# Four graph layers in one kernel: the last chunk of both softmax stages in two pieces

## The chip, the cores and the metric

The kernel runs on one core of one Trainium2 chip. The metric is the device time of one execution in microseconds. Before the change it is 9201.39 us, the median of three runs (9200.03 to 9203.79).

## What is computed

Four graph layers follow each other on 12500 nodes with 64 features and 212500 edges; each adds its result to `x` and normalises it. The first layer is a sum over edges with degree factors, the third a plain sum, a product and a batch norm. The second and the fourth are attention layers, and these two the change touches. Cut to what matters:

```python
# layer 2
attn = a_src_node[src] + a_dst_node[dst] + edge_attr @ W_edge          # 4 heads
attn = where(attn >= 0, attn, 0.2 * attn)
attn = exp(attn - max_over_dst(attn)[dst]);  attn = attn / (sum_over_dst(attn)[dst] + 1e-8)
out  = sum_over_dst(h[src] * attn)
# layer 4
kv = msg_src[src] + msg_dst[dst];  w = mlp(edge_attr_64);  tp = kv * edge_weight * w
k, v = split(tp @ W_kv + b_kv)
alpha = softmax_over_dst(q[dst] . k);  out = sum_over_dst(v * alpha) @ W_proj + b_proj
```

## The kernel before, in words

The edges are sorted by destination. Each of 128 partitions holds 1664 consecutive edges (`COLS`), and an edge stage walks over them in 26 chunks of 64 columns (`CHUNKS`, `STEP`), numbered 0 to 25. A column is one edge in each partition. Per destination, sums and maxima are running sums along the columns: `tensor_tensor_scan` on VectorE with a factor that is 0 where a new destination begins. `scan` (L814) issues one such scan over 64 columns of one feature. The state of a chunk's last column is the initial value of the next chunk's scans. The running rows, 72 numbers each (64 sums, 4 denominators, 4 maxima), are stored to `run_softmax`. When all are there, `carry_phase` mends what crosses from one partition to the next, and the node phase gathers each destination's last row. A barrier of all engines stands between phases.

Stage two is `attention_phase` (L1168). GpSimd gathers one column of source rows with one indirect DMA (L1242). Of a chunk's 64 columns, one or two are gathered by SP and by ScalarE with single DMAs (`by_sp`, `by_act`); in chunk 25 GpSimd gathers 62. `rows` is a ring of four chunks. VectorE does, per chunk: the scans of `at`; a wait for all 64 columns (`s_rows`, `s_by_sp`, `s_by_act`); seven small operations and four maximum scans (L1274 to L1289), which end with `s_exp`; ScalarE's two exponentials (L1320, L1322); then `falls` (L1291), the product of the 64x64 rows by the weights (L1293), and 68 scans (`softmax_scans`), 64 of sums and 4 of denominators. `s_scan` then lets SP store 64 columns of `run` (L1220).

Stage four is `transformer_phase` (L1679). GpSimd gathers 63 columns of chunk 25 into one of two buffers of `rows` (L724, `gather_chunk`), one semaphore for each 16 columns (`PIECES = 4`). A chunk has eight groups of eight columns (`GROUPS`). For group n, TensorE turns the rows (`turned`, L1935 and L1938), VectorE multiplies by `weight` (L1833), TensorE makes `keys` and `values` (L1950), ScalarE reads the values into `run` (L1900), VectorE multiplies keys by queries (L1850). TensorE works in the order turn n, products n-1. Between these steps VectorE does the scans of the neighbours: in groups 0 to 3 the 68 sum scans of the chunk before (`sum_scans`), in groups 4 to 7 and a little later 132 scans of the next chunk's `at`. After group 7 come the sum over each head (L1854), the maxima, the exponential (L1908), and the product of values and weights (L1876). The last chunk has no successor. Its 68 sum scans stand alone behind everything (L1880 to L1885), and then comes its store (L1756).

Of the kernel before, what the change touches and what calls it, by code (L numbers as in the profile page):

```python
# [60 lines left out]
RING2 = 4  # L61
LOADS, PIECE = 32, 16
# [1095 lines left out]

def softmax_scans(dve, nc, run, fall, grow, data, s_scan):

    for head in range(HEADS):
        factor = fall.rearrange("p j h -> p (j h)")[:, ds(head, STEP, HEADS)]
# [6 lines left out]
def attention_phase(nc, io, g, dram):  # L1170
    with ExitStack() as stack:
# [17 lines left out]
        s_near = m.sem("near_in")  # L1189
# [6 lines left out]
        def _(sp):  # L1196
# [27 lines left out]
            for h in range(2):  # L1224
                sp.wait_ge(s_out[h], 16 + 16 * (CHUNKS // 2))

        @block.gpsimd
        def _(pool):
# [5 lines left out]
            for ch in range(CHUNKS):  # L1234
# [6 lines left out]
                for u in range(by_pool(2, ch)):  # L1241
                    pool.indirect_dma_start(out=rows[:, k, u, :], out_offset=None, in_=dram["table1"],  # L1242
                                            in_offset=bass.IndirectOffsetOnAxis(ap=src[:, ch * STEP + u:ch * STEP + u + 1], axis=0)
                                            ).then_inc(s_rows[k], 16)

        @block.vector
        def _(dve):
# [7 lines left out]
            def chunk(c, h):  # L1255
                ch, slot = 2 * c + h, (2 * c + h) % RING2
                step = stepper(dve, s_dve, 2 + ch * STEPS)
                fall, grow = delta[:, 0, :, :], delta[:, 1, :, :]
# [12 lines left out]
                dve.wait_ge(s_rows[slot], 16 * so_far(by_pool, 2, ch, RING2))  # L1271
                dve.wait_ge(s_by_sp[slot], 16 * P * so_far(by_sp, 2, ch, RING2))
                dve.wait_ge(s_by_act[slot], 16 * P * so_far(by_act, 2, ch, RING2))
                step(nc.vector.tensor_tensor(fall, rows[:, slot, :, FEAT:FEAT + HEADS], at[:, h, 1:STEP + 1, :], ALU.add))  # L1274
                dve.wait_ge(s_score, ch + 1)
                nc.vector.tensor_tensor(fall, score[:, h, 0:STEP * HEADS].rearrange("p (j h) -> p j h", h=HEADS),
                                        fall, ALU.add).then_inc(s_read, 1)
                dve.wait_ge(s_read, ch + 3)
# [3 lines left out]
                for k in range(HEADS):  # L1282
                    last = scan(nc, run[:, h, :, :], fall, keep[:, :], SUMS + k, SROW, HEADS, ALU.mult, ALU.max, df=k)
                step(last)

                step(nc.vector.tensor_tensor(fall, run[:, h, 0:STEP, SUMS:SROW], run[:, h, 1:STEP + 1, SUMS:SROW],
                                             ALU.subtract))
                step(nc.vector.tensor_scalar(fall, fall, 0.0, None, ALU.min))
                nc.vector.tensor_tensor(grow, grow, run[:, h, 1:STEP + 1, SUMS:SROW], ALU.subtract).then_inc(s_exp, 1)  # L1289
                dve.wait_ge(s_expd, ch + 1)  # L1290
                step(nc.vector.tensor_tensor(falls[:, :, :], fall, bc(keep[:, :], HEADS), ALU.mult))  # L1291
                h4 = rows[:, slot, :, 0:FEAT].rearrange("p j (h d) -> p j h d", d=HDIM)
                step(nc.vector.tensor_tensor(h4, h4, bc(grows[:, :, :], HDIM), ALU.mult))  # L1293
                assert step.count[0] == STEPS
                softmax_scans(dve, nc, run[:, h, :, :], falls[:, :, :], grow, rows[:, slot, :, :], s_scan)
# [5 lines left out]
        def _(act):  # L1301
# [15 lines left out]
            for ch in range(CHUNKS):  # L1317
                h = ch % 2
                act.wait_ge(s_exp, ch + 1)
                nc.scalar.activation(grows[:, :, :], delta[:, 1, :, :], ACT.Exp).then_inc(s_grow, 1)  # L1320
                act.wait_ge(s_grow, ch + 1)
# [357 lines left out]
def transformer_phase(nc, io, g, dram):  # L1679
# [4 lines left out]
    with ExitStack() as stack:  # L1684
# [91 lines left out]
        def _(dve):  # L1776
# [106 lines left out]
            for head_ in range(HEADS):  # L1883
                last = sum_scans(1, head_)
# [253 lines left out]
```

## Time and profile before

| | us |
|---|---|
| median of three runs | 9201.39 |
| the profiled execution | 9196.41 |
| its span in the trace | 9194.6 |
| POOL (GpSimd) busy | 6757.9 (73%) |
| DVE (VectorE) busy | 4893.3 (53%) |
| PE (TensorE) busy | 3134.8 (34%) |
| ACT (ScalarE) busy | 860.0 (9%) |

The profile shows one execution. Busy time is that of the whole span, and the stages have different limits: the page's slices show POOL at seven tenths in nearly every edge stage, and VectorE between two and nine tenths. Where the stages end can be read only from the timeline. The mean granted clock of TensorE is 0.705 of full speed.

### The profile page before, as it was taken

How to read it: one execution, taken by the hardware profiler on the slowest of the kernel's cores; microseconds unless marked ns; L12 is line 12 of the kernel's file. 1: busy time of each engine (PE TensorE's matmuls, PEld its weight loads, DVE VectorE, ACT ScalarE, POOL GpSimd, SP SyncE). 2: the span in 40 equal slices, each digit the busy share in tenths (PEclk: the TensorE clock that was granted, in tenths of full speed). 3: DMA queues.
4: the chain of work that ended last, by engine and by line, in shares of the span. 5: the costliest groups of instructions: out<-in, count | busy, mean ns of one | idle time of the engine just before them, and what ended most of it. 6: DMA issues, size and time to landing. Idle time of an engine off the chain costs nothing. (4 is left out here: it accounts for less than half of the span.)

```text
span 9194.6 us, 108931 instructions
## 1 busy us (share of the span) xinstructions
PE 3134.8 (34%) x14951; PEld 2026.8 (22%) x14951; DVE 4893.3 (53%) x13905; ACT 860.0 (9%) x1678; POOL 6757.9 (73%) x7064
## 2 busy tenths in 40 slices
PE   5532221001000000000154555444135666666661
PEld 4422111001000000000011111111024545545541
DVE  9999665222233333333512222222259999999984
ACT  5300000000000000000122222112010000000000
POOL 7777777777777777776677777777757777777764
PEclk9999999996555555555576677666567666767775
DMA  1234434351233232322234333434143444443331
GB/s 48 69 128 126 124 100 127 106 197 55 51 71 80 62 71 71 79 62 73 89 101 127 110 101 110 119 110 119 59 112 133 143 143 143 143 143 130 132 106 55
DMA packets 413941, 949.30 MB, mean 103 GB/s; under 512 B 190546, under 2 KB 211458, under 8 KB 385871
## 3 DMA queue, kind: packets, MB, share of 16 engines
q0 software_dynamic: 225760, 239.45, 11.9%
q1 hardware_dynamic: 95699, 359.10, 11.8%
q10 hardware_dynamic: 91806, 344.51, 11.1%
q14 instruction: 591, 4.84, 0.2%
q8 instruction: 85, 1.39, 0.1%
HBM read 503.73 MB, written 438.76 MB: 103 GB/s over the span
## 5 line engine op out<-in xcount | busy, mean ns | idle before, releaser
L724 POOL DMA_INDIRECT edges_rows<-table,edges_idx x1632 | 1541.5, 945 | 501.3 <-issue 497.1
L339 POOL DMA_INDIRECT edges_rows<-x,edges_src x1608 | 1517.4, 944 | 514.5 <-issue 490.4
L1242 POOL DMA_INDIRECT edges_rows<-table,edges_src x1602 | 1515.4, 946 | 489.4 <-issue 488.8
L339 POOL DMA_INDIRECT first_rows<-table,first_src x1301 | 1250.2, 961 | 397.1 <-issue 397.1
L352 DVE TENSOR_TENSOR_SCAN edges_rows<-edges_keep,edges_last,edges_rows 128x64 f32<-128x64 f32 x1536 | 373.9, 327 | 1463.6 <-DMA edges_rows<-x,edges_src 1463.6
L818 DVE TENSOR_TENSOR_SCAN edges_at<-edges_factors,edges_at 128x64 f32<-128x64 f32 x3432 | 844.2, 325 | 0.0
L1337 PE MATMUL edges_score<-edges_w_edge,edges_attr 128*128 128x32 f32 x416 | 94.0, 402 | 1924.7 <-DMA edges_attr<-in_e 1924.7
L160 PE MATMUL first_count<-first_oh_lo,first_oh_hi 128*98 128x128 bf16 x3328 | 404.2, 315 | 784.9 <-DVE first_oh_lo L134 784.9
L1935 PE MATMUL edges_turned<-g_ident,edges_rows 128*128 128x128 f32 x1664 | 513.4, 400 | 389.3 <-DMA edges_rows<-table,edges_idx 298.9
L352 DVE TENSOR_TENSOR_SCAN first_rows<-first_flags,first_last,first_rows 128x64 f32<-128x64 f32 x1536 | 373.9, 327 | 498.5 <-issue 180.6
L1491 PE MATMUL edges_pre<-edges_hid,edges_fc 128*128 128x512 f32 x416 | 361.8, 966 | 789.9 <-ACT edges_hid L1445 789.8
L1274 DVE TENSOR_TENSOR edges_delta<-edges_rows,edges_at 128x256 f32<-128x256 f32 x26 | 11.2, 431 | 1094.4 <-issue 1016.6
L160 PEld LDWEIGHTS first_count<-first_oh_lo,first_oh_hi 128*98 128x98 bf16 x3328 | 360.4, 202 | 828.8 <-DVE first_oh_lo L134 828.8
L1950 PE MATMUL edges_keys<-edges_w_kv,edges_weight 128*128 128x128 f32 x1664 | 414.5, 338 | 335.6 <-DVE edges_weight L1833 331.4
L1337 PEld LDWEIGHTS edges_score<-edges_w_edge,edges_attr 128*128 128x128 f32 x416 | 90.6, 331 | 1928.1 <-DMA edges_attr<-in_e 1808.1
L1938 PE MATMUL edges_turned<-g_ident,edges_at 128*64 128x128 f32 x3328 | 462.2, 366 | 0.0
L1935 PEld LDWEIGHTS edges_turned<-g_ident,edges_rows 128*128 128x128 f32 x1664 | 329.4, 248 | 565.8 <-DMA edges_rows<-table,edges_idx 314.5
L818 DVE TENSOR_TENSOR_SCAN edges_run<-edges_factors,edges_run 128x64 f32<-128x64 f32 x1728 | 428.4, 327 | 0.0
L818 DVE TENSOR_TENSOR_SCAN edges_run<-edges_falls,edges_run,edges_rows 128x64 f32<-128x64 f32 x1664 | 411.7, 328 | 0.9
L134 DVE TENSOR_TENSOR first_oh_lo<-first_iota,first_flags 128x1408 bf16<-128x1408 bf16 (+1 forms) x208 | 404.9, 1947 | 0.0
L1950 PEld LDWEIGHTS edges_keys<-edges_w_kv,edges_weight 128*128 128x128 f32 x1664 | 317.2, 238 | 381.1 <-DVE edges_weight L1833 343.7
L1950 PE MATMUL edges_values<-edges_w_kv,edges_weight 128*128 128x128 f32 x1664 | 387.5, 322 | 0.0
(307 smaller groups left out, 6081.9 us busy)
## 6 DMA issues: line engine op xcount, KB each, us to landing
run_softmax<-edges_run SPq DMA_DIRECT2D x52, 2304.0 KB
at_dst<-first_zeros ACTq DMA_DIRECT2D x26, 4224.0 KB
edges_at<-at_dst ACTq DMA_DIRECT2D x26, 4224.0 KB
edges_rows<-table SPq DMA_DIRECT2D x4096, 0.3 KB
edges_rows<-table SPq DMA_DIRECT2D x4096, 0.2 KB
edges_rows<-x SPq DMA_DIRECT2D x3968, 0.2 KB
edges_rows<-table ACTq DMA_DIRECT2D x3840, 0.3 KB
edges_attr<-in_e ACTq DMA_DIRECT2D x26, 2048.0 KB
```

The costliest lines, as they stand in the source:

```text
L134: nc.vector.tensor_tensor(hist["oh_lo"][:, s, 0:own, :], hist["iota"][:, :].unsqueeze(1).to_broadcast([P, own, P]), bc(lo, P), ALU.is_equa ...
L160: last = nc.tensor.matmul(hist["count"][0:HI, c0:c0 + P], hist["oh_hi"][:, s, u, :], hist["oh_lo"][:, s, u, :], start=False, stop=False, s ...
L339: pool.indirect_dma_start(out=rows[:, k, u, :], out_offset=None, in_=table, in_offset=bass.IndirectOffsetOnAxis(ap=src[:, ch * STEP + u:ch ...
L352: last = nc.vector.tensor_tensor_scan(out=line, data0=keep, data1=line, initial=last_row[:, (ch - 1) % 2, f:f + 1] if ch else 0.0, op0=ALU ...
L724: pool.indirect_dma_start(out=rows[:, slot, u, 0:width], out_offset=None, in_=table, in_offset=bass.IndirectOffsetOnAxis(ap=idx[:, slot, u ...
L818: return nc.vector.tensor_tensor_scan(out=flat[:, ds(f + rw, STEP, rw)], data0=keep, data1=dflat[:, ds(df, STEP, dw)], initial=flat[:, ds( ...
L1242: pool.indirect_dma_start(out=rows[:, k, u, :], out_offset=None, in_=dram["table1"], in_offset=bass.IndirectOffsetOnAxis(ap=src[:, ch * ST ...
L1337: last = nc.tensor.matmul(score[:, h, k * 8 * HEADS:(k + 1) * 8 * HEADS], attr[:, h, k, :], w_edge[:, :], start=True, stop=True)
L1491: nc.tensor.matmul(pre[1][:, r % 2, :], w[1][:, :], hid[0][:, r % 2, :], start=True, stop=True).then_inc(s_mm[1], 1)
L1935: nc.tensor.matmul(out, rows[:, h, j:j + 2, :].rearrange("p a f -> p (a f)"), g["ident"][:, :], start=True, stop=False, skip_group_check=True)
L1938: last = nc.tensor.matmul(out[a * FEAT:(a + 1) * FEAT, :], at[:, h, 1 + j + a, FEAT:2 * FEAT], g["ident"][:, :], start=False, stop=a == 1, ...
L1950: last = nc.tensor.matmul(bank[:, i % 2, k * P:(k + 1) * P], weight[:, h, 4 * i + k, :], w_kv[:, part * P:(part + 1) * P], start=True, sto ...
```

## The change

The last chunk (25) of stage two is worked in pieces of 40 and 24 columns, that of stage four in pieces of 48 and 16. Each piece has its own maxima, exponentials, product, scans and store. `scan` takes its length from its data. In stage two the gathers of columns 40 to 61 of the last chunk signal `s_tail`. In stage four `PIECES` becomes 8 in every chunk, so TensorE waits for eight columns at a time; the last chunk is a function of its own, and in it TensorE makes the products of a group before it turns the next one, from group 6 on. All other chunks keep their order of work.

```diff
+CUT2, CUT4 = 40, 48
 def scan(nc, run, data, keep, f, rw, dw, op0, op1, df=None):
-    df = f if df is None else df
-    return nc.vector.tensor_tensor_scan(out=flat[:, ds(f + rw, STEP, rw)], data0=keep,
-                                        data1=dflat[:, ds(df, STEP, dw)], initial=flat[:, ds(f, 1)],
+    df, n = f if df is None else df, data.shape[1]
+    return nc.vector.tensor_tensor_scan(out=flat[:, ds(f + rw, n, rw)], data0=keep,
+                                        data1=dflat[:, ds(df, n, dw)], initial=flat[:, ds(f, 1)],
+def pieces(ch, cut):
+    return [(0, STEP)] if ch < CHUNKS - 1 else [(0, cut), (cut, STEP)]
# stage two, SP
-                sp.wait_ge(s_scan, ch + 3)
-                sp.dma_start(store[:, ch * STEP:(ch + 1) * STEP, :], run[:, h, 1:STEP + 1, :]).then_inc(s_out[h], 16)
+                for n, (lo, hi) in enumerate(pieces(ch, CUT2)):
+                    sp.wait_ge(s_scan, ch + 3 + n)
+                    sp.dma_start(store[:, ch * STEP + lo:ch * STEP + hi, :], run[:, h, lo + 1:hi + 1, :]).then_inc(s_out[h], 16)
# stage two, GpSimd
-                                            ).then_inc(s_rows[k], 16)
+                                            ).then_inc(s_rows[k] if ch < CHUNKS - 1 or u < CUT2 else s_tail, 16)
# stage two, VectorE: what stood from L1274 to the scans is now attend(), once for each piece
+                for n, (lo, hi) in enumerate(pieces(ch, CUT2)):
+                    if hi < STEP:
+                        dve.wait_ge(s_rows[slot], 16 * (so_far(by_pool, 2, ch, RING2) - by_pool(2, ch) + CUT2))
+                    else:
+                        if lo:
+                            dve.wait_ge(s_tail, 16 * (by_pool(2, ch) - CUT2))
...
+                    attend(ch, h, slot, step, n, lo, hi)
# stage two, ScalarE
+                for n, (lo, hi) in enumerate(pieces(ch, CUT2)):
+                    act.wait_ge(s_exp, ch + 1 + n)
+                    nc.scalar.activation(grows[:, lo:hi, :], delta[:, 1, lo:hi, :], ACT.Exp).then_inc(s_grow, 1)
+                    act.wait_ge(s_grow, ch + 1 + n)
+                    nc.scalar.activation(delta[:, :, lo:hi, :], delta[:, :, lo:hi, :], ACT.Exp).then_inc(s_expd, 1)
# stage four
-    PIECES = 4
+    PIECES = GROUPS
+    CUTG = CUT4 // 8
...
+            def last_chunk(ch, h):
...
+                for n in range(CUTG):
+                    times_turned(n)
+                    if n < HEADS:
+                        last = sum_scans(1 - h, n)
+                        if n == HEADS - 1:
+                            last.then_inc(s_scan, 1)
+                    if n >= 1:
+                        times_keys(n - 1)
+                times_keys(CUTG - 1)
...
+                maxima(0, 0, CUT4)
+                times_turned(CUTG)
+                products(0, 0, CUT4)
+                sum_scans(h, 0, 0, CUT4)
+                sum_scans(h, 1, 0, CUT4)
+                times_turned(CUTG + 1)
+                times_keys(CUTG)
+                sum_scans(h, 2, 0, CUT4)
+                sum_scans(h, 3, 0, CUT4).then_inc(s_scan, 1)
+                times_keys(CUTG + 1)
+                maxima(1, CUT4, STEP)
+                products(1, CUT4, STEP)
+                dve.wait_ge(s_scan, CHUNKS + 1)
+                for n in range(HEADS):
+                    last = sum_scans(h, n, CUT4, STEP)
+                last.then_inc(s_scan, 1)
# stage four, TensorE
+                for n in range(GROUPS + 1):
+                    if last and n >= CUTG:
+                        products(ch, h, n - 1)
                     if n < GROUPS:
+                        turn(ch, h, c, n)
+                    if n >= 1 and not (last and n >= CUTG):
+                        products(ch, h, n - 1)
```

`maxima` holds what stood from L1854 to L1865, `products` what stood from L1871 to L1876, on the columns of a piece. ScalarE reads the values of the first six groups, makes the first exponential, then the values of the last two and the second exponential.

## Rows read from the trace of the kernel before

**Rows 1.** Groups by line, POOL: busy us, mean ns; idle before, what ended it.
```profile
L724 POOL DMA_INDIRECT edges_rows<-table,edges_idx x1632 | 1541.5, 945 | 501.3 <-issue 497.1 <-DMA edges_idx<-in_src 3.9 <-PE edges_turned L1938 0.3
L1242 POOL DMA_INDIRECT edges_rows<-table,edges_src x1602 | 1515.4, 946 | 489.4 <-issue 488.8 <-DMA edges_src<-in_src 0.6
```
**Rows 2.** Timeline, stage two's end: start us, us, engine, line, what [idle before].
```profile
4302.03 0.94 POOL L1242 DMA_INDIRECT edges_rows<-table,edges_src  x1 [0.30 <-issue]
...
4329.49 0.94 POOL L1242 DMA_INDIRECT edges_rows<-table,edges_src  x1 [0.30 <-issue]
4331.94 0.42 DVE L1274 TENSOR_TENSOR edges_delta<-edges_rows,edges_at 128x256 f32<-128x256 f32 x1 [48.81 <-issue]
...
4336.00 0.39 ACT L1320 ACTIVATE edges_grows<-edges_delta 128x256 f32<-128x256 f32 x1 [76.46 <-DVE edges_delta L1289]
4336.42 0.63 ACT L1322 ACTIVATE edges_delta<-edges_delta 128x512 f32<-128x512 f32 x1
...
4342.00 3.98 DVE L818 TENSOR_TENSOR_SCAN edges_run<-edges_falls,edges_run,edges_rows 128x64 f32<-128x64 f32 x16
...
4358.57 0.33 SPq L1220 DMA_DIRECT2D run_softmax<-edges_run  x1
4366.51 0.33 SPq L856 DMA_DIRECT2D carry_end<-run_softmax  x1
```
**Rows 3.** Timeline, stage four, the last gather of chunk 25.
```profile
8925.69 0.94 POOL L724 DMA_INDIRECT edges_rows<-table,edges_idx  x1 [0.30 <-issue]
```
**Rows 4.** Timeline, stage four, TensorE in chunk 25.
```profile
8909.42 0.49 PE L1935 MATMUL edges_turned<-g_ident,edges_rows 128*128 128x128 f32 x2 [3.07 <-DMA edges_rows<-table,edges_idx]
...
8913.44 0.80 PE L1950 MATMUL edges_keys<-edges_w_kv,edges_weight 128*128 128x128 f32 x2
...
8917.02 0.64 PE L1935 MATMUL edges_turned<-g_ident,edges_rows 128*128 128x128 f32 x2
...
8928.05 0.80 PE L1935 MATMUL edges_turned<-g_ident,edges_rows 128*128 128x128 f32 x2 [5.43 <-DMA edges_rows<-table,edges_idx]
...
8933.46 0.80 PE L1950 MATMUL edges_keys<-edges_w_kv,edges_weight 128*128 128x128 f32 x2
```
**Rows 5.** Timeline, stage four, VectorE from the last groups to the end.
```profile
8933.58 0.69 DVE L1833 TENSOR_TENSOR edges_weight<-edges_turned,edges_weight 128x512 f32<-128x512 f32 x1 [10.24 <-PE edges_turned L1938]
...
8943.89 4.42 DVE L1854 TENSOR_REDUCE edges_delta<-edges_at 128x256 f32<-128x4096 f32 x1
...
8952.29 0.43 DVE L1871 TENSOR_TENSOR edges_factors<-edges_delta,g_keep 128x256 f32<-128x256 f32 x1 [0.69 <-ACT edges_delta L1908]
...
8958.02 3.98 DVE L818 TENSOR_TENSOR_SCAN edges_run<-edges_factors,edges_run 128x64 f32<-128x64 f32 x16
```
**Rows 6.** Timeline, the queue of SP at stage four's end.
```profile
8974.59 0.32 SPq L1756 DMA_DIRECT2D run_softmax<-edges_run  x1
8982.55 0.32 SPq L856 DMA_DIRECT2D carry_end<-run_softmax  x1
```
**Rows 7.** Groups by line and shape, VectorE: scans of three lengths.
```profile
L352 DVE TENSOR_TENSOR_SCAN edges_rows<-edges_keep,edges_rows 128x64 f32<-128x64 f32 x64 | 12.0, 281 | 88.0 <-DMA edges_rows<-x,edges_src 88.0
L887 DVE TENSOR_TENSOR_SCAN carry_peak<-carry_fac,carry_flip 68x128 f32<-68x128 f32 x2 | 0.8, 422 | 0.1
L580 DVE TENSOR_TENSOR_SCAN first_upto<-first_one,first_deg 128x98 f32<-128x98 f32 x1 | 0.4, 362 | 0.0
```
**Rows 8.** Timeline, stage three's last store of 256 KB, eight columns of 64.
```profile
6558.61 0.32 SPq L385 DMA_DIRECT2D run_sum<-edges_rows  x1
6561.75 0.33 SPq L856 DMA_DIRECT2D carry_end<-run_sum  x1
```
**Rows 9.** Timeline, chunk 24: a landing under load.
```profile
8821.51 0.80 PE L1935 MATMUL edges_turned<-g_ident,edges_rows 128*128 128x128 f32 x2 [4.60 <-DMA edges_rows<-table,edges_idx]
```
**Rows 10.** Windows, chunk 24's gathers: us, busy of each engine (count), PEclk, DMA share, GB/s.
```profile
8769.40:8848.00 78.60, 50.30 (x320) 36.87 (x320) 72.71 (x238) 5.91 (x10) 59.42 (x63) 0.74 0.40 140
```
**Rows 11.** Windows, group 6 of chunk 25 being turned after a wait; columns as rows 10.
```profile
8928.00:8933.40 5.40, 5.35 (x24) 3.20 (x24) 0.00 (x0) 0.00 (x0) 0.00 (x0) 0.50 0.00 0
```

More of the change, by code:

```diff
@@ L1224, in _ @@
             for h in range(2):
-                sp.wait_ge(s_out[h], 16 + 16 * (CHUNKS // 2))
+                sp.wait_ge(s_out[h], 16 + 16 * (CHUNKS // 2 + h))
         @block.gpsimd
@@ L1811, in _, with chunk @@
             head(spread_scans(0, 0, QROW))
-            def chunk(c, h, end):
+            def chunk(c, h):
                 ch = 2 * c + h
@@ L1840, in chunk @@
                             last.then_inc(s_scan, 1)
-                    elif more:
+                    else:
                         if n == HEADS:
@@ L1887, in _ @@
+            for ch in range(CHUNKS - 1):
+                chunk(ch // 2, ch % 2)
+            last_chunk(CHUNKS - 1, 1)
         @block.scalar
@@ L1891, in _, with read_values @@
                 act.dma_start(at[:, h, 1:STEP + 1, :], spread[:, h * STEP:(h + 1) * STEP, :]).then_inc(s_at[h], 16)
-            def chunk(c, h, last):
-                ch = 2 * c + h
-                act.wait_ge(s_out[h], (c + 1) * 16)
-                for i in range(GROUPS):
+            def read_values(ch, h, first, end):
+                for i in range(first, end):
                     act.wait_ge(s_mm, ch * GROUPS + i + 1)
@@ L1913, in _, with turn, products @@
         def _(pe):
+            def turn(ch, h, c, n):
+                if n < PIECES - 1:
+                    pe.wait_ge(s_rows[h][n], (c + 1) * 16 * PCOLS)
+                else:
+                    pe.wait_ge(s_rows[h][n], 16 * (so_far(by_pool, 4, ch, 2) - (c + 1) * (STEP - PCOLS)))
+                    pe.wait_ge(s_by_sp[h], 16 * P * so_far(by_sp, 4, ch, 2))
+                if n == 0:
+                    pe.wait_ge(s_near, ch + 1)
+                pe.wait_ge(s_tp, ch * GROUPS + n + 1)
+                for k in range(4):
+                    j = 2 * (4 * n + k)
+                    out = turned[:, n % 2, k * P:(k + 1) * P]
+                    nc.tensor.matmul(out, rows[:, h, j:j + 2, :].rearrange("p a f -> p (a f)"), g["ident"][:, :],
+                                     start=True, stop=False, skip_group_check=True)
+                    for a in range(2):
+                        last = nc.tensor.matmul(out[a * FEAT:(a + 1) * FEAT, :], at[:, h, 1 + j + a, FEAT:2 * FEAT],
+                                                g["ident"][:, :], start=False, stop=a == 1,
+                                                skip_group_check=True)
+                last.then_inc(s_turn, 1)
+            def products(ch, h, i):
+                pe.wait_ge(s_tp, ch * GROUPS + i + 3)
+                pe.wait_ge(s_k, ch * GROUPS + i + 1)
+                pe.wait_ge(s_v, ch * GROUPS + i + 1)
+                for k in range(4):
+                    for bank, part in ((keys, 0), (values, 1)):
+                        last = nc.tensor.matmul(bank[:, i % 2, k * P:(k + 1) * P], weight[:, h, 4 * i + k, :],
+                                                w_kv[:, part * P:(part + 1) * P], start=True, stop=True)
+                last.then_inc(s_mm, 1)
             pe.sem_inc(s_turn, 2 * GROUPS)
```

166 lines of the change are left out of this document (88 added, 78 removed).

## The prediction, made before the change was run

> **What bounds the kernel now.** I read the page first, then POOL's groups by line, then the timeline at the ends of stages two and four. POOL's groups decide the steady part: the 1602 gathers of stage two take 946 ns each, and the idle time before them is "issue" but for 0.6 us; in stage four 1632 take 945 ns with 4.2 us of true waiting [rows 1]. A gather therefore comes every 1.25 us whatever the other engines do, and what isn't behind the last gather of a stage costs nothing. So I read what follows it. In stage two the last gather starts at 4329.49, VectorE begins the last chunk at 4331.94, SP stores at 4358.57 and the next phase opens with SP's load at 4366.51 [rows 2]: 26.63 us of VectorE and ScalarE and 7.94 us of store and barrier, both on the path. In stage four the last gather starts at 8925.69 [rows 3], TensorE starts on its rows at 8928.05 [rows 4], the scans begin at 8958.02 [rows 5], the store at 8974.59, the next phase at 8982.55 [rows 6]. The change works on these two tails.
>
> **Prices.** An elementwise operation takes 4.42 us for 4096 elements and 0.42 for 256 [rows 2, 5]: 1.042 ns per element. ScalarE takes 0.63 us for 512 and 0.39 for 256 [rows 2]: 0.94 ns. For a scan, 128 elements take 422 ns, 98 take 362 and 64 take 281 [rows 7]: 2.0 to 2.4 ns per element, 2.2 over the whole. The 68 scans of a tail are pipelined: 16.57 us from 4342.00 to 4358.57 [rows 2], 0.244 each. Less 64 x 2.2 ns that leaves 0.103 us fixed, so I take 0.190 us for 40 columns, 0.208 for 48, 0.156 for 24 and 0.138 for 16. No scan shorter than 64 is in the trace. One end of the bound is that length saves nothing below 64 (0.244), the other that all of the time is length (0.092 for 24, 0.061 for 16, 0.183 for 48). I take the slope, since the three lengths lie close to one line. For the store, 2304 KB take 7.94 us up to the next phase [rows 2], 256 KB take 3.14 [rows 8]: 2.34 ns per KB over some 2.5 us that don't depend on size. The rows are for two tensors, but the phases behind them open in the same way.
>
> The Trainium skill prices the scan in two places. "DVE: opcode table, instruction layouts, handler registers and perf-mode slots", section "Datapath and trigger behaviour", says that it runs at half throughput, and "Vector Engine (DVE) Microarchitecture Reference", "Measured stream behaviour on trn2", gives 1.0417 ns per element and about 75 ns per instruction after overlap. The slope, doubled to 2.08 ns, agrees with the line through [rows 7]; the fixed part would be 28 ns under mine, an estimate of 5.7 us more gain over the 204 shorter scans on the path. "VectorE: DVE Perf Modes", section on the TRN2 errata, speaks against the change: each instruction pays an exposed latency, and it advises tiles of 512 elements or more. By that rule 16 or 24 columns are poor tiles; in the limit that is the first rival below, whose time is worked out there from rows.
>
> **Stage two, the second piece.** Its landing doesn't move: 4331.94. Against 64 columns, 24 columns drop 160 elements from each small operation. The five two-operand ones before the exponential lose 0.83 us, the two others some 0.2, the four maximum scans 4 x 40 x 2.2 ns = 0.35: 1.4 us. ScalarE's two lose 160 and 320 elements: 0.45. Then `falls` loses 0.17, the product 2560 elements, 2.67, and the 68 scans 68 x 0.088 = 6.0. Together 10.7 of 26.63 us. The second store has 864 KB in place of 2304: 1440 x 2.34 ns = 3.4 us less. Stage two gives 14.1 us.
>
> **Stage two, the first piece** must be hidden. Its 40th gather is the one at 4302.03, 22 ahead of the last, and lands after the same 2.45 us, at 4304.5 [rows 2]. VectorE is idle then (48.81 us before 4331.94). The piece takes 26.63 - 24/40 x 10.7 = 20.2 us and ends at 4324.7, 7.2 us before the second piece can begin. Two more exponentials on ScalarE, 68 more scans, seven more small operations all lie in this gap. SP has nothing queued behind the first store; all its fetches are done. The store has 1440 KB, some 5.9 us with its fixed part by the line above, and ends about 4330.6. If the cover were gone, all 20 us would stand in the path.
>
> Does that store hold back the last gathers? Such a thing exists: in chunk 24 TensorE could turn columns 16 to 31 only at 8821.51 [rows 9]; chunk 24's 63 gathers fill the window of [rows 10] from 8769.4 at 1.25 us each, so column 31 was issued at 8808.1, 13 us before, in place of 2.4. Here the data part of the store is 3.4 us long and starts 5 us before the last gather is issued at 4329.49. I take 0, with a bound of 3.4.
>
> **Stage four, steady chunks.** `PIECES = 8` makes TensorE wait for 8 columns, not 16. It lets TensorE and VectorE start groups 0, 2, 4 and 6 up to 10 us earlier. VectorE is busy 72.71 of the 78.60 us of a chunk's gathers [rows 10]; it would use the earlier rows to run ahead and then wait at the last group. POOL's pace stays, so this is worth 0 up to the last chunk. The 8 added semaphores, and one in stage two, I set at 0: no engine has work in them.
>
> **Stage four, the last chunk.** By [rows 4], columns 32 to 47 are landed at 8909.42. After the change groups 0 to 4 are done by then, since group 4 needs columns up to 39 only, some 10 us earlier. TensorE turns group 5 (4.0 us, as 8909.42 to 8913.44), makes products 4 (3.6, as 8913.44 to 8917.02) and products 5, 2.1 to 3.6 us. VectorE's `times_keys(5)` ends near 8921.1. Then, from [rows 5] with the prices above:
> - `maxima(0)` on 48 columns: 7.7 us for 64 (8943.89 to 8951.6), less 1.07 in the reduction and 0.45 in the rest, plus a copy or two of 0.2: 6.6, to 8927.7. `times_turned(6)` 0.6, to 8928.3; its rows (column 55) were gathered 8.7 us before the last.
> - `products(0)`: 5.4 us for 64 (8952.29 to 8957.7), less 1.2: to 8932.5. The exponential hides behind `times_turned(6)`.
> - 34 scans of 48: 7.1, to 8939.6. TensorE meanwhile makes products 6 and turns group 7, whose rows are there at 8928.05; even at its slow pace (5.4 us a turn, 8928.05 to 8933.46 [rows 4]) this ends near 8937.5. `times_turned(7)`, `times_keys(6)` 1.2, 34 scans 7.1, to 8947.9; the store of 48 columns is issued here.
> - `times_keys(7)` 0.6; `maxima(1)` 7.7 - 3.2 - 1.4 = 3.1, exponential 0.34, `products(1)` 5.4 - 3.6 = 1.8, to 8953.7; 68 scans of 16 take 9.4: 8963.1.
> The store is issued at 8963.1 in place of 8974.59, 11.5 us earlier, and its 576 KB end the stage in 7.96 - 1728 x 2.34 ns = 3.9 us, 4.0 less. The first store, about 6.6 us long, is over by 8955. Stage four gives 15.5 us.
>
> **Sum.** 14.1 + 15.5 = 29.6; I take off 0.6 for a dozen added waits of some 0.05 us: 29 us. The profiled execution, 9196.41 us (span 9194.6), would come to 9167.4. It is 5.0 us under the median of the runs, and I carry that difference along: 9201.4 - 29 = 9172.4.
>
> **Rivals.**
> 1. Short scans cost what long ones do (0.244 us). Then stage two loses 68 x 0.088 = 6.0 of its gain, stage four 68 x 0.036 + 68 x 0.106 = 9.7; 13.3 us are left: 9188.1. For it: nothing under 64 is seen, and VectorE has a floor under any instruction. Against: three lengths on one line. 8 in 100.
> 2. A wait takes the place of the work. The two candidates are the late landing of stage two's last gathers (up to 3.4 us) and, in stage four, TensorE's slow clock in products 5, 6 and turn 7 (up to 1.5 us each where VectorE has no other work). With both, some 6 us go and 23 are left: 9178. 12 in 100, and still faster.
> 3. Slower, by TensorE's clock in stage four. Turning a group took 5.4 us after a wait [rows 4], at a granted clock of 0.50 (1.2 GHz) [rows 11], and products 3.6. Were every group of every chunk to run so, TensorE would need 9.0 us a group, VectorE's share is about 7.3 (25 scans of 0.244 and two products of 0.6); eight groups add some 13 us to a chunk against a slack of 5.9 [rows 10]. 7 us for each of 24 chunks are 170 us: 9371. It decides as soon as the added idle passes 5.9 us a chunk. Against it: smaller pieces give shorter waits, not longer ones, and the amount of work is the same. 3 in 100.
> 4. The pieces bring nothing because VectorE isn't free in time: the first piece of stage two would have to take 27 us in place of 20. It costs at most that stage's gain: 9187. 4 in 100.
>
> **How the numbers follow.** The forecast has 73 in 100. With the fixed part of the scan as the unknown, it runs from 9188 (rival 1) down to the other bound, all time in the length: 4.4 us in stage two, 68 x 0.025 + 68 x 0.077 = 6.9 in stage four more gain, 9161. The range is 9162 to 9188, which takes in rivals 1, 2 and 4 and leaves out rival 3 and the outer part. 0.2% is 18.4 us, about what a measurement of this kernel can tell from no change. Faster by more: the forecast and rival 2, less a little for their own errors, 0.82. Within: rivals 1 and 4 and that rest, 0.14. Slower: 0.04.
>
> **What would show it.** After stage two's last gather, VectorE's first operation should come after the same 2.45 us; from it to SP's store 16 us, from there to the next phase 4.6. The first store should stand near 4325. Scans of 24 should be 0.156 us apart, those of 16 0.138. In stage four the last store should stand 37 us behind the start of the last gather (48.9 before), and 3.9 us before the next phase. POOL's pace in both stages should be 1.25 us. A pace that changed, or VectorE waiting for TensorE after `maxima(0)`, would make the prediction wrong.

## The result, and the profile after

The changed kernel takes 9173.21 us, the median of 8 runs (9171.61 to 9177.39), against 9201.99 for the kernel before in the same comparison: 28.8 us less, ratio 0.9969 with a 95% interval of 0.9960 to 0.9978. A second comparison on another occasion, further down, gave 24.2 us less (ratio 0.9973, 0.9962 to 0.9983). The forecast was 9172.4. The number was met, but not every step was: the gain was put some 5 us too high, and the starting point 5 us too high as well.

I measure both stages from the start of the last gather to SP's first load in the next phase, and call this the tail. Before it was 37.0 us in stage two (4329.49 to 4366.51, [rows 2]) and 56.9 in stage four (8925.69 to 8982.55, [rows 3, 6]).

The timeline of the changed kernel at the end of stage two, same columns as [rows 2]:

```profile
4305.06 0.33 DVE L1294 TENSOR_TENSOR edges_delta<-edges_rows,edges_at 128x160 f32<-128x160 f32 x1 [21.43 <-DMA edges_rows<-table,edges_src]
...
4312.39 3.18 DVE L819 TENSOR_TENSOR_SCAN edges_run<-edges_falls,edges_run,edges_rows 128x40 f32<-128x40 f32 x16
...
4325.56 0.33 SPq L1227 DMA_DIRECT2D run_softmax<-edges_run  x1
...
4330.01 0.94 POOL L1249 DMA_INDIRECT edges_rows<-table,edges_src  x1 [0.30 <-issue]
...
4332.44 0.26 DVE L1294 TENSOR_TENSOR edges_delta<-edges_rows,edges_at 128x96 f32<-128x96 f32 x1 [6.91 <-DMA edges_rows<-table,edges_src]
...
4337.94 2.70 DVE L819 TENSOR_TENSOR_SCAN edges_run<-edges_falls,edges_run,edges_rows 128x24 f32<-128x24 f32 x16
...
4349.09 0.32 SPq L1227 DMA_DIRECT2D run_softmax<-edges_run  x1
4353.65 0.32 SPq L857 DMA_DIRECT2D carry_end<-run_softmax  x1
```

The first piece runs from 4305.06 to its store at 4325.56, 20.5 us, and VectorE then waits 6.91 us: it is hidden. The second begins 2.43 us after the last gather's start, as before. Its store is issued at 4349.09, 16.65 us after 4332.44. The next phase opens 4.56 us later. The tail is 23.6 us, 13.4 less than before.

Stage four of the changed kernel in order of time, all engines. L2026 turns the rows (L1935 before), L1905 is the product with `turned`, L1911 that with `keys`, L1779 the store.

```profile
8894.11 0.35 SPq L1779 DMA_DIRECT2D run_softmax<-edges_run  x1
...
8895.19 0.94 POOL L725 DMA_INDIRECT edges_rows<-table,edges_idx  x1 [0.30 <-issue]
8895.19 0.68 DVE L1911 TENSOR_TENSOR edges_at<-edges_keys,edges_at 128x512 f32<-128x512 f32 x1
...
8901.91 0.80 PE L2026 MATMUL edges_turned<-g_ident,edges_rows 128*128 128x128 f32 x2 [8.42 <-DMA edges_rows<-table,edges_idx]
...
8907.33 0.80 PE L2041 MATMUL edges_keys<-edges_w_kv,edges_weight 128*128 128x128 f32 x2
8907.44 0.69 DVE L1905 TENSOR_TENSOR edges_weight<-edges_turned,edges_weight 128x512 f32<-128x512 f32 x1 [11.58 <-PE edges_turned L2029]
8910.43 0.69 DVE L1911 TENSOR_TENSOR edges_at<-edges_keys,edges_at 128x512 f32<-128x512 f32 x1 [2.30 <-PE edges_values L2041]
8912.22 0.69 DVE L1911 TENSOR_TENSOR edges_at<-edges_keys,edges_at 128x512 f32<-128x512 f32 x1 [1.09 <-PE edges_values L2041]
...
8913.93 0.94 POOL L725 DMA_INDIRECT edges_rows<-table,edges_idx  x1 [0.30 <-issue]
...
8919.38 0.68 DVE L1905 TENSOR_TENSOR edges_weight<-edges_turned,edges_weight 128x512 f32<-128x512 f32 x1
...
8924.24 3.44 DVE L819 TENSOR_TENSOR_SCAN edges_run<-edges_factors,edges_run 128x48 f32<-128x48 f32 x16
...
8939.75 0.32 SPq L1779 DMA_DIRECT2D run_softmax<-edges_run  x1
...
8945.73 2.46 DVE L819 TENSOR_TENSOR_SCAN edges_run<-edges_factors,edges_run 128x16 f32<-128x16 f32 x16
...
8955.89 0.32 SPq L1779 DMA_DIRECT2D run_softmax<-edges_run  x1
8959.80 0.32 SPq L857 DMA_DIRECT2D carry_end<-run_softmax  x1
```

The tail is 45.9 us (8913.93 to 8959.80), 11.0 less than before. From the store behind the last scan to the next phase it takes 3.91 us. The line that matters is TensorE's at 8901.91. Column 47 is gathered at 8895.19, 15 gathers before the last, and is needed for group 5. Before, it could be used 2.45 us after its gather began (8906.97 to 8909.42 [rows 4]); now it takes 6.72 us. VectorE stands idle for 11.58 us, and from 8912.2 on it has hardly a gap until the last store. SP's store of chunk 24, 2304 KB, was issued at 8894.11, 1.1 us ahead of that gather. In the kernel before it was issued at 8911.15, behind the landing of column 47. Below are windows, columns as in [rows 10]: the whole wait, with POOL's seven gathers, DMA at 0.86 and 333 GB/s; then the microseconds in which the traffic ends, just as the column becomes usable; last, the turning of group 5:

```profile
8894.20:8901.90 7.70, 0.00 (x0) 0.00 (x0) 1.66 (x3) 0.00 (x0) 5.87 (x7) 0.61 0.86 333
...
8900.00:8901.00 1.00, 0.00 (x0) 0.00 (x0) 0.00 (x0) 0.00 (x0) 0.80 (x1) 0.50 0.87 320
8901.00:8902.00 1.00, 0.09 (x1) 0.09 (x1) 0.00 (x0) 0.00 (x0) 0.70 (x2) 0.50 0.52 133
8902.00:8903.00 1.00, 1.00 (x6) 0.71 (x6) 0.00 (x0) 0.00 (x0) 0.69 (x2) 0.50 0.03 6
...
8901.90:8907.40 5.50, 5.49 (x25) 3.27 (x25) 0.00 (x0) 0.00 (x0) 4.27 (x5) 0.50 0.13 29
```

TensorE then turned group 5 in 5.4 us (8901.91 to 8907.33) at a granted clock of 0.50; in the kernel before it took 4.0.

The steady part didn't move. From the page of the changed kernel: POOL's gathers take what they took in [rows 1], and the mean granted clock is 0.708 (0.705 before).

```profile
L725 POOL DMA_INDIRECT edges_rows<-table,edges_idx x1632 | 1541.8, 945 | 501.3 <-issue 497.4
L1249 POOL DMA_INDIRECT edges_rows<-table,edges_src x1602 | 1514.8, 946 | 489.3 <-issue 488.7
```

So the two tails lose 24.4 us and the span 23.0 (9194.6 to 9171.6). The other 1.4 us lie in other phases, and which is not shown.

### The profile page after: what moved, and what is told of

Same layout as the page of the kernel before. It is cut to its first block and busy times, and to the rows that moved or that the text cites. A ratio compares the mean times of both kernels' runs of the same rounds, so it can differ in the third digit from the quotient of the medians.

```text
span 9171.6 us, 109203 instructions
## 1 busy us (share of the span) xinstructions
PE 3108.4 (34%) x14951; PEld 2007.5 (22%) x14951; DVE 4912.5 (54%) x14067; ACT 860.1 (9%) x1681; POOL 6757.6 (74%) x7064
## 5 line engine op out<-in xcount | busy, mean ns | idle before, releaser
L2026 PE MATMUL edges_turned<-g_ident,edges_rows 128*128 128x128 f32 x1664 | 493.3, 386 | 469.0 <-DMA edges_rows<-table,edges_idx 378.7
L1512 PE MATMUL edges_pre<-edges_hid,edges_fc 128*128 128x512 f32 x416 | 367.2, 979 | 778.5 <-ACT edges_hid L1466 774.5
L2026 PEld LDWEIGHTS edges_turned<-g_ident,edges_rows 128*128 128x128 f32 x1664 | 313.2, 236 | 640.9 <-DMA edges_rows<-table,edges_idx 405.0
L819 DVE TENSOR_TENSOR_SCAN edges_run<-edges_factors,edges_run 128x64 f32<-128x64 f32 (+2 forms) x1792 | 435.9, 320 | 0.1
L819 DVE TENSOR_TENSOR_SCAN edges_run<-edges_falls,edges_run,edges_rows 128x64 f32<-128x64 f32 (+2 forms) x1728 | 419.2, 323 | 0.9
L1518 PE MATMUL edges_pre<-edges_hid,edges_fc 128*128 128x512 f32 x416 | 361.8, 970 | 91.8 <-ACT edges_hid L1472 91.8
```

The source lines that it names most:

```text
L819: return nc.vector.tensor_tensor_scan(out=flat[:, ds(f + rw, n, rw)], data0=keep, data1=dflat[:, ds(df, n, dw)], initial=flat[:, ds(f, 1)] ...
L1512: nc.tensor.matmul(pre[1][:, r % 2, :], w[1][:, :], hid[0][:, r % 2, :], start=True, stop=True).then_inc(s_mm[1], 1)
L1518: nc.tensor.matmul(pre[2][:, r % 2, :], w[2][:, :], hid[1][:, r % 2, :], start=True, stop=True).then_inc(s_mm[2], 1)
L2026: nc.tensor.matmul(out, rows[:, h, j:j + 2, :].rearrange("p a f -> p (a f)"), g["ident"][:, :], start=True, stop=False, skip_group_check=True)
```

## The experiments

The runs stand beside three medians of before: 9197.74 us for the two single stages, the finer semaphores alone and the two held stores; 9197.93 for the changed kernel once more, the one store, the other cut and all together with five groups; 9197.35 for six groups, eight groups and the new last chunk with the old semaphores. Before ran once beside the half store, in 9202.03. The tails come from each run's profile.

**One stage at a time.** The first kernel has the new `attention_phase` and the old `transformer_phase`, the second the reverse.

```diff
 # first kernel, against the changed one
-    PIECES = GROUPS
+    PIECES = 4
...
-            for ch in range(CHUNKS - 1):
-                chunk(ch // 2, ch % 2)
-            last_chunk(CHUNKS - 1, 1)
+            every_chunk(chunk)
 # second kernel, against the changed one
-                for n, (lo, hi) in enumerate(pieces(ch, CUT2)):
-                    sp.wait_ge(s_scan, ch + 3 + n)
+                sp.wait_ge(s_scan, ch + 3)
```

> Stage two as changed (pieces of 40 and 24), stage four as before. In the two profiles the tail of stage two, from the start of the last gather to the next phase's first load, went from 37.0 to 23.7 us. Theory A (the gain is what the two tails lose, and nothing else): 13.4 us faster than before in the median, tail of stage two 23.7, tail of stage four 56.9 as before. Theory B (the medians differ by 28.8 us and the two spans by only 23.0, so some gain lies outside the tails): more than 13.4 here, or more than 11 with stage four alone, so that the two add up to 29.

> Stage four as changed (eight semaphores, pieces of 48 and 16), stage two as before. Theory A: 11.0 us faster than before, as the tail of stage four went from 56.9 to 45.9 us in the two profiles. Theory B: some 15.5 us, as forecast, with the missing 4.5 us of the profile being that one execution's. A late landing of columns 40 to 47 (6.7 us after their last gather began, in place of 2.45) should be seen again by A, not by B.

Stage two alone: 9184.23 us, 13.5 less (ratio 0.9985, 0.9976 to 0.9994), tails 23.7 and 58.2. The 58.2 belongs to the same stage four that had 56.9 before, so the tail of one trace is good to some 1.3 us. Stage four alone: 9185.69 us, 12.1 less (0.9987, 0.9978 to 0.9996), tails 37.1 and 47.3. The late column was there again: gathered at 8909.7, used at 8916.79, the store of chunk 24 issued at 8908.92.

```profile
8916.79 0.80 PE L2011 MATMUL edges_turned<-g_ident,edges_rows 128*128 128x128 f32 x2 [9.03 <-DMA edges_rows<-table,edges_idx]
```

**The changed kernel once more**, on one chip with others:

> The changed kernel once more, against before on one chip together with the other kernels. Theory A (the tails and nothing else): the two tails lose 13.3 and 10.9 us in the traces, and stage two alone gave 13.5, stage four alone 12.1, so some 24.5 to 25.5 us here, and the 28.8 of the first comparison was its scatter (its interval is 20 to 37). Theory B (the two halves help each other): 28 or more.

9173.69 us, 24.2 less than before, tails 23.6 and 44.4. The two halves add up to 25.6. The tails speak for theory A: each half changes only its own, and together they lose 24 to 26 us. The medians alone could not tell, as each has an interval of some 8 us either way; the 20 to 37 us of the first comparison hold 24 as well as 28.8. In this trace column 47 took 5.04 us to become usable (8893.20 to 8898.24), in place of 6.72, and the tail is 1.5 us shorter.

**The finer semaphores alone**, in the kernel before:

```diff
-    PIECES = 4
+    PIECES = GROUPS
```

> The kernel before with eight semaphores for 64 columns of stage four in place of four, nothing else. Forecast theory: VectorE runs ahead in stage four and waits later, nothing is gained or lost at the end: within 1 us of before. VectorE's last chunk should begin some 6 us earlier against the last gather, and so should the store of chunk 24. Rival: the finer waits shift TensorE's clock or the landings, and the end moves by more than 3 us, either way.

9192.53 us, 5.2 less; the interval of the ratio (0.9985 to 1.0003) takes in no change, but the tail shows where it comes from: 52.1 us in place of 56.9. My expectation of "within 1 us" was wrong for the tail. Before, groups 6 and 7 both waited for the last column [rows 4]; with eight semaphores only group 7 does. The rows of VectorE, last gather at 8927.77:

```profile
8934.82 0.69 DVE L1833 TENSOR_TENSOR edges_weight<-edges_turned,edges_weight 128x512 f32<-128x512 f32 x1 [6.70 <-PE edges_turned L1938]
8938.52 0.69 DVE L1850 TENSOR_TENSOR edges_at<-edges_keys,edges_at 128x512 f32<-128x512 f32 x1 [3.01 <-PE edges_values L1950]
8940.36 0.69 DVE L1850 TENSOR_TENSOR edges_at<-edges_keys,edges_at 128x512 f32<-128x512 f32 x1 [1.14 <-PE edges_values L1950]
8940.97 0.16 DVE L1852 COPY edges_run<-edges_run 128x4 f32<-128x4 f32 x1
8941.16 4.42 DVE L1854 TENSOR_REDUCE edges_delta<-edges_at 128x256 f32<-128x4096 f32 x1
```

The reduction over the heads begins 13.4 us after the last gather's start, in place of 18.2 (8925.69 to 8943.89, [rows 3, 5]). The store of chunk 24 came earlier too, at 8905.76, 22.0 us ahead of the last gather in place of 14.5. Column 47 took 5.1 us here; in this kernel it had slack.

**The new last chunk with the old semaphores**:

```diff
-    PIECES = GROUPS
+    PIECES = 4
...
-                if n < PIECES - 1:
-                    pe.wait_ge(s_rows[h][n], (c + 1) * 16 * PCOLS)
+                piece = n * PIECES // GROUPS
+                if piece < PIECES - 1:
+                    pe.wait_ge(s_rows[h][piece], (c + 1) * 16 * PCOLS)
...
```

> The changed kernel with four semaphores for 64 columns in stage four, as before the change, so the new last chunk without the finer waits. Theory A (finer waits free groups 4 and 6 earlier, but let VectorE run ahead and so put the store of chunk 24 onto the landing of column 47): no such collision here, column 47 lands after 2.45 us, but groups 4 and 5 start together and group 6 only with the last column; the tail is 48, 2 us over the changed kernel. Rival (the finer waits bring nothing once the last chunk is split): 45.9 or less.

9174.44 us, 22.9 less than before, tail of stage four 48.5. Column 47 is used 2.5 us after its gather began (8895.8 to 8898.31), with no store beside it. As expected, there are two effects: the finer waits bring group 6 forward, and put the store of chunk 24 onto column 47. The changed kernel's tails (45.9 and 44.4) are 2.6 to 4.1 us shorter, the one with the old stage two (47.3) 1.2 us; the medians, 22.9 and 24.2 us of gain, don't tell the two apart.

**The two stores held back.** That of stage two's first piece waits for columns 40 to 61, that of chunk 24 for six groups of chunk 25:

```diff
 # stage two, SP
                     sp.wait_ge(s_scan, ch + 3 + n)
+                    if ch == CHUNKS - 1 and n == 0:
+                        sp.wait_ge(s_tail, 16 * (by_pool(2, ch) - CUT2))
 # stage four, SP
                     sp.wait_ge(s_scan, ch + 2 + n)
+                    if ch == CHUNKS - 2:
+                        sp.wait_ge(s_turn, (ch + 3) * GROUPS + CUTG)
```

> The changed kernel, with SP holding two stores back: in stage two the first piece's store until columns 40 to 61 have landed, in stage four the store of chunk 24 until TensorE has turned six groups of chunk 25. Theory A (the store of chunk 24, issued at 8894.1, held back columns 40 to 47, which TensorE got only at 8901.9, 6.7 us after their last gather began): columns 47 land after 2.45 us, stage four's tail falls from 45.9 to 41.6, the whole to 4 us under the changed kernel. Rival (the late start was TensorE's own, or the DMA rings' with no tie to that store): tail stays at 45.9. In stage two both expect the tail at 23.7 within 0.5, as nothing there waited for the landing (2.45 us).

9168.65 us, 29.1 less than before; in this comparison the changed kernel itself wasn't run, and the 29.1 stand beside its 28.8 and 24.2 of the two others, so the medians can't show what the hold gave. The tails do: they are 23.6 and 41.6, where 41.6 was expected. The timeline of POOL and TensorE:

```profile
8893.42 0.94 POOL L725 DMA_INDIRECT edges_rows<-table,edges_idx  x1 [0.30 <-issue]
...
8895.94 0.49 PE L2030 MATMUL edges_turned<-g_ident,edges_rows 128*128 128x128 f32 x2 [1.97 <-DMA edges_rows<-table,edges_idx]
```

Column 47 is used 2.5 us after its gather began: the hold changed only the store's time, and the 4.2 us of landing came back. The tail fell by 4.3 us against one trace of the changed kernel and by 2.9 against the other, in which the column had been 2.6 us late. In both, the tail without the lateness is 41.6 to 41.8, and with the store held it is 41.6. In stage two the hold changed nothing.

**Half of that store**: 32 columns of chunk 24 at once, 32 when all groups are turned.

```diff
-                for n, (lo, hi) in enumerate(pieces(ch, CUT4)):
-                    sp.wait_ge(s_scan, ch + 2 + n)
+                for n, (lo, hi) in enumerate(pieces(ch, CUT4) if ch != CHUNKS - 2 else [(0, STEP // 2), (STEP // 2, STEP)]):
+                    sp.wait_ge(s_scan, ch + 2 + n * (ch != CHUNKS - 2))
+                    if ch == CHUNKS - 2 and n == 1:
+                        sp.wait_ge(s_turn, (ch + 3) * GROUPS + 8)
```

> The changed kernel with the store of chunk 24 in two halves: 32 columns (1152 KB) when its scans are done, as now, and 32 when all groups of chunk 25 are turned. In six traces so far in which that store was under way, the column gathered beside it could be used 7.8 to 8.4 us after the store's issue, which is as long as the store itself takes (7.9). Theory A (the landing waits for as long as the store's bytes flow): with half the bytes it is usable some 5.2 us after the issue (2.5 + 1152 x 2.34 ns), 2.7 us earlier than in the changed kernel, and the tail is 43. Rival (a fixed disturbance by any store that starts just ahead): usable again 7.9 us after the issue, tail 45 to 46.

One execution, 9168.68 us, too few to weigh against the one of before; tail of stage four 42.8. The store was issued at 8889.41, 3.5 us ahead of column 47's gather (8892.94), and the column was used at 8895.41, 2.5 us after its gather began and 6.0 after the store. That is the undisturbed landing. The windows, columns as in [rows 10], show why: the half store had passed 0.4 us or so after the gather began.

```profile
8892.00:8893.00 1.00, 0.00 (x0) 0.00 (x0) 0.00 (x0) 0.00 (x0) 0.70 (x2) 1.00 1.14 442
8893.00:8894.00 1.00, 0.00 (x0) 0.00 (x0) 0.00 (x0) 0.00 (x0) 0.89 (x1) 1.00 0.41 99
8894.00:8895.00 1.00, 0.00 (x0) 0.00 (x0) 0.00 (x0) 0.00 (x0) 0.81 (x1) 1.00 0.16 33
...
8895.40:8900.90 5.50, 5.49 (x25) 3.28 (x25) 0.00 (x0) 0.00 (x0) 4.24 (x5) 0.50 0.15 26
```

In the run of the changed kernel with nearly the same lead (3.3 us) the whole store let it land only 8.3 us after its issue. The rival, 7.9 us after any store, falls. Since the two hardly overlapped, the run doesn't show how long a half store with a shorter lead would hold a column back. The last line tells why the tail is 42.8 and not the 41.6 of the held store: both landings were in time, but here TensorE turned group 5 in 5.5 us at a granted clock of 0.50, there in 4.6 (8895.94 to 8900.58) at 0.61, and VectorE was done with group 5 1.3 us later against the last gather.

**One store.** Both stages work in two pieces, but store 64 columns behind the last scan.

```diff
-                for n, (lo, hi) in enumerate(pieces(ch, CUT2)):
+                for n, (lo, hi) in [(len(pieces(ch, CUT2)) - 1, (0, STEP))]:
...
-                for n, (lo, hi) in enumerate(pieces(ch, CUT4)):
+                for n, (lo, hi) in [(len(pieces(ch, CUT4)) - 1, (0, STEP))]:
```

> The changed kernel with its work in two pieces, but with one store of 64 columns (2304 KB) behind the last scan in both stages. Forecast theory (2.34 ns per KB over a fixed 2.5 us): store to next phase 7.9 us in place of 4.6 in stage two and of 3.9 in stage four, tails 27.1 and 49.9, 7.4 us slower than the changed kernel. Rival (the end of a store is mostly fixed cost and the pieces' gain is VectorE's): tails within 2 us of 23.7 and 45.9.

9181.08 us, 7.4 more than the changed kernel in the same comparison (9173.69). Tails 27.0 and 49.6; the store and the next phase, in SP's timeline, are 7.94 and 8.00 us apart:

```profile
4347.44 0.33 SPq L1227 DMA_DIRECT2D run_softmax<-edges_run  x1
4355.38 0.33 SPq L857 DMA_DIRECT2D carry_end<-run_softmax  x1
...
8958.30 0.32 SPq L1779 DMA_DIRECT2D run_softmax<-edges_run  x1
8966.30 0.32 SPq L857 DMA_DIRECT2D carry_end<-run_softmax  x1
```

A good 7 us of the gain are the shorter store's; the rest comes from having less work behind the last landing, and in stage four from the finer waits.

**Another cut.** Stage four in 40 and 24 columns. The first piece is ready a group earlier, and three groups are spread over its scans:

```diff
-CUT2, CUT4 = 40, 48
+CUT2, CUT4 = 40, 40
...
                 sum_scans(h, 0, 0, CUT4)
-                sum_scans(h, 1, 0, CUT4)
                 times_turned(CUTG + 1)
                 times_keys(CUTG)
+                sum_scans(h, 1, 0, CUT4)
                 sum_scans(h, 2, 0, CUT4)
+                times_turned(CUTG + 2)
+                times_keys(CUTG + 1)
                 sum_scans(h, 3, 0, CUT4).then_inc(s_scan, 1)
-                times_keys(CUTG + 1)
+                times_keys(CUTG + 2)
```

> The changed kernel with stage four cut into 40 and 24 columns in place of 48 and 16; VectorE's order in the last chunk is spread over three late groups. In the changed kernel VectorE stood idle for 11.6 us ahead of group 5, with group 4 done. Theory A (VectorE's work behind group 5 sets the end, 43 us with no real gap): the idle time takes in the maxima of the first piece, the tail falls from 45.9 by 6 to 9 us, in spite of 8 more columns in the second piece (68 scans x 15 ns, 288 KB more to store). Rival (the last landing and TensorE's chain behind it set the end, so a longer second piece only adds): tail 47 to 49.

9164.29 us, 33.6 less than before and 9.4 less than the changed kernel beside it. The tail is 36.5, 8 to 9 us less than in the changed kernel's two traces. VectorE's work was the limit: it now does the first maxima in the time in which it had stood idle.

**All together**: the kernel with the other cut, with stage two cut into 44 and 20 columns and both stores held, in three forms of the second hold. As first written it followed the cut (`CUTG` is 5 here) and waited for five groups; then 6 and 8 stood in its place:

```diff
-CUT2, CUT4 = 40, 40
+CUT2, CUT4 = 44, 40
...
+                    if ch == CHUNKS - 2:
+                        sp.wait_ge(s_turn, (ch + 3) * GROUPS + CUTG)
```

> All together: both stores held back as in the run before, stage four cut into 40 and 24, stage two into 44 and 20. Theory A: stage two's tail 22.3 (four columns fewer at 0.24 us of work and 0.34 us of store in all; the first piece, 21.5 us from 4310, just ends ahead of the landing), stage four's 6 to 9 us under 41.5, so 33 to 36. In all 36 to 39 us faster than before. Rival for stage two: the longer first piece ends after the landing and delays the second; then the tail is 23.7 or more.

> The version with cuts of 44 and 40 once more, with the store of chunk 24 held back until six groups of chunk 25 are turned. In the run before it was released after five, at 8897.0, ahead of the landing of column 47, and TensorE got that column 7.0 us after its gather began, as in the changed kernel: this hold missed its aim. Theory A: column 47 lands after 2.45 us, group 5 starts 4.6 us earlier, and the tail falls from 37.5 by the 3.4 to 3.9 us that VectorE waited for groups 5 and 6, to 33.6 to 34.5. Rival: with 40 and 24 the chain behind the last landing sets the end by now, and the tail stays within 1 us of 37.

> The same with the store of chunk 24 held until all eight groups are turned, so that no landing of the last chunk meets it. Theory A: as the run with six groups, or up to 1 us less if the store still delays column 55 or the last one there. Rival: the held store pushes back the first piece's store behind it on SP, and that one the last; then the time from the last store to the next phase grows from 4.7 us.

Five groups: 9160.19 us, 37.7 less than before (0.9958, 0.9945 to 0.9972), tails 22.4 and 37.5. The median lies in the 36 to 39 us that were expected, the tail of stage four above its 33 to 36. Six: 9163.68, 33.7 less (0.9963, 0.9949 to 0.9976), tails 22.5 and 38.1. Eight: 9162.21, 35.1 less (0.9960, 0.9947 to 0.9974), tails 22.4 and 34.7. The medians don't tell the three apart; the tails do. With five groups the store went out at 8896.98, 0.8 us ahead of column 47, and that landed after 7.1 us. With six, column 47 landed after 2.5 us, but the store went out at 8903.98 and met column 55, which was gathered at 8906.5 and used at 8911.99. The expected 33.6 to 34.5 was missed for this reason. These are TensorE's waits with six groups:

```profile
8898.87 0.49 PE L2032 MATMUL edges_turned<-g_ident,edges_rows 128*128 128x128 f32 x2 [2.24 <-DMA edges_rows<-table,edges_idx]
...
8911.99 0.79 PE L2032 MATMUL edges_turned<-g_ident,edges_rows 128*128 128x128 f32 x2 [3.53 <-DMA edges_rows<-table,edges_idx]
```

With eight, every landing took 2.5 to 2.6 us, the store went out behind them, and SP opened the next phase 34.7 us after the last gather began. That is 3.4 us less than with six, where at most 1 was expected: column 55 had been 3.0 us late there. The rival that a held store would push back the last one doesn't show. In stage two, 44 and 20 gave 22.4 to 22.5 us, 1.2 less than 40 and 24, as expected.

## Why the prediction held, and where it didn't

- **What bounds the kernel.** Right: the pace of the gathers is the same, and the gain is in the two tails; each stage alone gives what its tail loses.
- **Stage two, second piece.** The store was priced exactly (4.56 us, forecast 4.6), the landing too. VectorE's part took 16.65 us against 15.95. The mis-sized term is the scan: 24 columns came every 0.164 us in place of 0.156 (11.15 us from 4337.94 to 4349.09 for 68), which is 0.5 of the 0.7 us. The stage gave 13.4 of 14.1 us.
- **Stage two, first piece.** Right: 20.5 us for 20.2, ended at 4325.56, hidden with 6.9 us to spare. Its store cost the last gather nothing, which landed after 2.43 us; holding it back changed the tail by less than 0.1 us.
- **Stage four, steady chunks.** The step said that the earlier rows are "worth 0 up to the last chunk", since VectorE would only wait later. That is true of the pace and missed a consequence: by running ahead, VectorE also releases SP's store of chunk 24 earlier, 19.8 us ahead of the last gather's start in place of 14.5. The finer semaphores do this alone: in the kernel before they move it to 22.0 us ahead.
- **Stage four, last chunk.** This is the step that failed. It took the landing of column 47 from a trace in which no store lay beside it, and added "4.0 us, as 8909.42 to 8913.44" from there. Against the last gather the column came 4.3 us later. Against the last gather's start, the end of `times_keys(5)` was forecast at -4.6 us and came at -1.1; `maxima(0)` at +2.0 and +5.5; the first store at +22.2 and +25.8 (8939.75); the last at +37.4 and +42.0. The first 3.5 us are a sum of four: the landing 4.3 late, the turning of group 5 1.4 longer (5.4 us at a granted clock of 0.50, not 4.0), and 0.7 and 1.5 back, because products 4 and 5 took less than forecast (2.9 and 1.8 us). VectorE carries the 3.5 to the end because it has no other gap. Another 0.8 us come from the 68 scans of 16 (0.149 us in place of 0.138). Holding that one store gave a tail of 41.6, where the forecast's own times make 41.3; so the landing is the term that failed, and the others nearly cancel. The stage gave 11.0 of 15.5 us.
- **The sum and the median.** In the traces 24.4 us of the forecast 29.6. The forecast then carried along that the profiled execution lay 5.0 us under the median of before. That distance didn't carry over: the medians of before in the three later comparisons with many runs, 9197.4 to 9197.9, lie only 1.0 to 1.5 us over the profiled execution, and the changed kernel's profile lies 0.2 us beside its median. For the profiled execution the forecast was 9167.4, and 9173.4 came: 6.0 us off. The gain put too high and the starting point put too high cancelled, and that 9172.4 and 9173.2 agree so closely is luck. The spans, the tails, the second comparison and the two halves make 23 to 26 us the better figure for the change.
- **The rivals.** Short scans don't cost what long ones do: 0.149, 0.164, 0.194, 0.209 us for 16, 24, 40, 48 elements, 0.244 for 64. Rival 2, a wait in place of the work, is what happened, with 3.5 us in stage four. It named the wrong landing: I looked for the collision in stage two, where the first piece's store stands beside the last gathers, and it was in stage four. It had TensorE's slow clock right as a price, "up to 1.5 us", but for other steps than the one it met, the turning of group 5. Rivals 3 and 4 did not come; the mean clock was 0.708.
- **What the rows could have told.** Beside the late landing of [rows 9] the forecast set the mean traffic of a whole chunk, 140 GB/s [rows 10]. In shorter windows of the same trace, up to the first use of column 31, the DMA engines are full. Three large transfers had been issued together: a load of 4224 KB by ScalarE at 8801.63, a store of 2304 KB at 8801.85 and a load of 2048 KB at 8803.07, both by SP.

```profile
8805.00:8810.00 5.00, 0.00 (x0) 0.00 (x0) 4.90 (x7) 0.00 (x0) 3.78 (x5) 0.50 1.02 429
...
8816.00:8821.50 5.50, 0.91 (x5) 0.61 (x3) 5.50 (x22) 0.44 (x1) 4.28 (x5) 0.50 1.04 396
```

What the runs show is harsher: rows gathered beside the store could be used only when the store was about through. Why stays open, as the traces here don't show how the packets took turns.

## What to carry to other kernels

Where a stage ends behind a last transfer, cut the last unit of work so that all but a small piece is done and stored before that transfer lands; price the piece with the fixed cost of each instruction, and choose the cut so that the engine has no gap before the landing (here, in stage four, 40 and 24 beat 48 and 16 by 8 to 9 us of tail). A change that lets one engine run ahead also moves the transfers that it releases; list the large ones and look at which small, awaited transfer each now meets, in windows of a few microseconds and not in the mean of a stage. A profiled execution's distance from the median is not to be carried to the next kernel.

## What the runs showed that I had not expected

In the last chunk of stage four a column of gathered rows that meets no store is usable 2.4 to 2.6 us after its gather begins, wherever TensorE waited for one. With a 2304 KB store issued 0.8 to 3.3 us ahead of the gather, it was usable 7.8 to 8.4 us after the store's issue, in all eight cases here (column 47 in seven traces, column 55 in one). In the changed kernel that is 8894.11 to 8901.91, 7.8 us, and the traffic ends in the same microsecond. A half store with a lead of 3.5 us was through before it mattered. The second surprise is the 4.8 us that four more semaphores per buffer gave in the kernel before, with no other change.
